# Adaptive-norm transformer layer: bias band read back from DRAM as f16 halves, and FFN weight scales moved ahead of the bias table on VectorE

**Profile.** One profiled execution on the slowest core, in us unless ns is written; L12 is line 12 of the kernel. 1 busy time (PEld: TensorE's weight loads), 2 busy tenths in 40 slices (PEclk: granted clock), 3 DMA queues, 4 the chain that ended last, 5 costly groups with the idle time before them and its releaser, 6 DMA issues.

```text
span 3288.8 us, 67878 instructions
## 1 busy us (share of the span) xinstructions
PE 3150.3 (96%) x22404; PEld 1877.6 (57%) x22404; DVE 2822.5 (86%) x9960; ACT 2137.1 (65%) x3389; POOL 1720.8 (52%) x2104
## 2 busy tenths in 40 slices
PE   4899999999999999999999999999999999999985
PEld 1345565656656565655566555565665556656555
DVE  6678888888988888888888998888889888888865
ACT  2566676666666766666666666766666666666652
POOL 3415555555555555555555555555555555555455
PEclk7899999999999999999999999999999999999997
DMA  8344433334443324444233444332344423244000
GB/s 206 65 78 81 83 77 57 63 69 83 84 85 66 60 59 78 86 83 83 55 64 64 83 86 83 72 60 61 71 84 83 86 59 63 63 79 80 21 23 13
DMA packets 200187, 238.39 MB, mean 72 GB/s; under 512 B 23600, under 2 KB 178640, under 8 KB 199808
## 3 DMA queue, kind: packets, MB, share of 16 engines
q1 hardware_dynamic: 199840, 234.06, 36.9%
HBM read 164.57 MB, written 67.31 MB: 71 GB/s over the span
## 4 chain that ended last, share of the span: by engine, by line
PE 73%; issue 8%; DVE 7%; ACT 7%; POOL 4%; DMA 1%; DVEq 0%; SPq 0%; ACTq 0%; POOLq 0%
PE ps_x L676 21%; PE ps_o L665 11%; PE rings L630 11%; PE rings L647 11%; PE ps_x L704 6%; PE rings L633 4%; ACT probs L819 3%; PE ps_x L711 3%; POOL hidden L1356 2%; PE ps_x L722 1%; DVE scale L1107 1%; ACT tanh L928 1%; ACT magic L847 1%; DVE row_max L1072 1%; DVE hidden L1177 1%
## 5 line engine op out<-in xcount | busy, mean ns | idle before, releaser
L1072 DVE CUSTOM_DVE_ANT_0 rings<-rings,band_z 128x512 f32<-128x512 f32 x2048 | 1415.9, 696 | 98.2 <-issue 95.2
L819 ACT ACTIVATE probs<-rings 128x1024 f32<-128x1024 f32 x1024 | 1048.0, 1023 | 435.9 <-PE rings L633 434.8
L647 PE MATMUL rings<-k_rows,q_rows 120*128 120x512 bf16 x2048 | 789.4, 386 | 26.3 <-DVE row_max L1072 24.4
L630 PE MATMUL rings<-q_rows,k_rows 121*128 121x512 bf16 x2048 | 702.7, 383 | 30.5 <-ACT probs L819 28.0
L633 PEld LDWEIGHTS rings<-rev,band_t 128*128 128x128 f16 x5632 | 409.6, 98 | 289.4 <-issue 0.8
L665 PE MATMUL ps_o<-probs,values 128*32 128x512 f32 x4096 | 545.6, 605 | 0.0
L633 PE MATMUL rings<-rev,band_t 128*128 128x64 f16 x5632 | 500.7, 192 | 0.0
L647 PEld LDWEIGHTS rings<-k_rows,q_rows 120*128 120x128 bf16 x2048 | 197.2, 96 | 493.6 <-DVE row_max L1072 380.7
L1356 POOL TENSOR_TENSOR hidden<-hidden,inv 128x704 f32<-128x704 f32 x128 | 178.4, 1394 | 446.2 <-DVE inv L1111 446.2
L676 PE MATMUL ps_x<-w_gu_h,xq_h 128*128 128x512 f32 (+1 forms) x768 | 356.8, 465 | 1.1 <-DVE xq_l L1117 1.1
L1171 DVE SCALAR_TENSOR_TENSOR tanh<-tanh,ps_x 128x256 f32<-128x256 f32 (+1 forms) x384 | 152.7, 398 | 165.4 <-ACT tanh L928 163.2
(11 more groups left out here) (180 smaller groups left out, 6557.2 us busy)
## 6 DMA issues: line engine op xcount, KB each, us to landing
parts_dram<-parts SPq DMA_DIRECT2D x128, 384.0 KB, 2.6
q_rows<-parts_dram SPq DMA_DIRECT2D x384, 128.0 KB, 5.5
k_rows<-parts_dram SPq DMA_DIRECT2D x384, 128.0 KB, 8.0
mod_rows<-mod_rows_dram SPq DMA_DIRECT2D x32, 640.0 KB, 10.1
x_in<-in_x SPq DMA_DIRECT2D x32, 512.0 KB, 5.3
x_mid<-in_x SPq DMA_DIRECT2D x128, 128.0 KB, 2.0
out<-x_mid SPq DMA_DIRECT2D x128, 128.0 KB, 2.5
k_rows<-band_dram SPq DMA_DIRECT2D x2, 1024.0 KB, 9.5
```

The source lines that it names most:

```text
L630: mm(ps_s[:, bank, :], kr[0:ROW_MAX + 1, h, k0:k0 + P], qr[0:ROW_MAX + 1, h, :], start=True, stop=False)
L647: mm(ps_m[:, bank, :], q_rows[par][0:ROW_MAX, h, j * P:(j + 1) * P], k_rows[par][0:ROW_MAX, h, :], start=True, stop=True).then_inc(mscores ...
L819: A(prob_pair(s, j), ps_s, ACT.Exp).then_inc(exp_done, 1)
L1072: v.tensor_tensor_reduce(ps, ps, band_z[:, bias:bias + S], 1.0, LOWEST, ALU.add, ALU.max, row_max[:, par, 4 * h + j:4 * h + j + 1]).then_i ...
```

**Starting point.**

- time, median of 3 runs: 3291.3 us (3290.97 to 3291.54)
- the profiled execution: 3290.7 us, span 3288.8 us
- TensorE busy: 3150.3 us (96%)
- VectorE busy: 2822.5 us (86%)
- ScalarE busy: 2137.1 us (65%)
- GpSimd busy: 1720.8 us (52%)
- mean granted TensorE clock: 0.982
- HBM read, written: 164.57 MB, 67.31 MB

**Computes.**

```python
mod = (_silu(L0_c) @ L0_wmod).reshape(B, 6, 1, -1)          # sa, ca, ga, sb, cb, gb
h = _layernorm(x, axis=-1) * (1 + ca) + sa
    # attention
    scores = jnp.einsum('bhqd,bhkd->bhqk', q * scale, k)
    position_bias = rel_bias[bucket].transpose(2, 0, 1)[None]  # depends on key - query alone
    scores = scores + position_bias * 8.0
    ctx_out = softmax(scores) @ v @ Wo + bo
x = x + ga * ctx_out
h = _layernorm(x, axis=-1) * (1 + cb) + sb
    # ffn: fp4_linear quantizes x and w in blocks of 16 by max(abs(block)) / 6
    y = fp4_linear(silu(fp4_linear(h, w_gate)) * fp4_linear(h, w_up), w_down)
x = x + gb * y
```

**Change tried.** The band is split on chip: ScalarE writes its f16 rounding (`band_hi`) where it wrote the f32 band, and VectorE writes the remainder in f16 (`band_lo`) beside it, as a new first step of `mod_and_bias_tables`. The store has the same 32 KB, now 16 rows of 512 high and 512 low values. The reads take f16 elements straight into `hank2_half` (high part) and into the two halves of `band_t` (high part, remainder), half as many bytes each; the first of them is now that of `hank2_half`, and none waits for TensorE any more. Three VectorE operations go: the cast to `hank2_half`, the copy into `band_t`, and the subtraction in its upper half. The copies from PSUM into `band_z` become a function of their own, `band_table`, called after `weight_scales`. The store of the band is issued ahead of the load of `q_rows`'s constant rows, and `place_consts` waits for `mrow` instead of the end of the table.

```diff
-        band_sb = o_t[0:H, :]
-        hank1 = flat(k_rows[1]).rearrange("p (h n) -> p h n", h=H)
-        hank2 = wm[:, 0:H * 3 * HALF].rearrange("p (h n) -> p h n", h=H)
+        band_half = o_t[0:H, :].bitcast(F16)
+        band_hi, band_lo = band_half[:, 0:S], band_half[:, S:2 * S]
...
+            sp.wait_ge(su_dve, SD["lo"])
+            sp.dma_start(band_dram.bitcast(F16), band_half).then_inc(band_stored, 16)
             sp.wait_ge(su_act, SA["ind"])
             sp.dma_start(q_rows[0][CR], ind[CR].unsqueeze(1).broadcast_to([P - ROWS_QK, H, S])).then_inc(consts_placed, 16)
-            sp.wait_ge(su_act, SA["band"])
-            sp.dma_start(band_dram, band_sb).then_inc(band_stored, 16)
             sp.wait_ge(band_stored, 16)
-            sp.wait_ge(su_pe, SP_["mod"])
-            vec = band_dram
+            vec = band_dram.bitcast(F16)
+            sp.dma_start(hank2_half, bass.AP(vec.tensor, vec.offset,
+                                             [[1, P], [2 * S, H], [1, 3 * HALF]])).then_inc(band_loaded, 16)
             for half in range(2):
-                sp.dma_start(hank1[HALF * half:HALF * (half + 1)],
-                             bass.AP(vec.tensor, vec.offset, [[1, HALF], [S, H], [1, 2 * P]])).then_inc(band_loaded, 16)
-            sp.dma_start(hank2, bass.AP(vec.tensor, vec.offset,
-                                        [[1, P], [S, H], [1, 3 * HALF]])).then_inc(band_loaded, 16)
+                sp.dma_start(band_t[HALF * half:HALF * (half + 1)],
+                             bass.AP(vec.tensor, vec.offset + S * half,
+                                     [[1, HALF], [2 * S, H], [1, 2 * P]])).then_inc(band_loaded, 16)
...
             def place_consts():
 
-                sp.wait_ge(su_dve, SD["end"])
+                sp.wait_ge(su_dve, SD["mrow"])
...
             pe.wait_ge(qkv_loaded, 80)
+            pe.wait_ge(su_dve, SD["lo"])
...
                 pe.wait_ge(su_act, SA["mod"])
+                pe.wait_ge(band_loaded, 48)
                 for i in range(H // 2):
-                    pe.wait_ge(su_dve, SD["hank"] + (i if i >= 3 else 0))
+                    pe.wait_ge(su_dve, SD["mrow"] + (i - 2 if i >= 3 else 0))
...
-            A(band_sb, setup_b[0:H, 0, :], ACT.Copy).then_inc(su_act, 1)
+            A(band_hi, setup_b[0:H, 0, :], ACT.Copy).then_inc(su_act, 1)
...
                 dve.wait_ge(su_act, SA["rel"])
+                step(v.tensor_tensor(band_lo, setup_b[0:H, 0, :], band_hi, ALU.subtract))
+                mark("lo")
...
                 mark("mrow")
-                dve.wait_ge(band_loaded, 48)
-                step(v.tensor_copy(hank2_half, hank2))
-                mark("hank")
-                step(v.tensor_copy(band_t[:], hank1))
-                step(v.tensor_tensor(band_t[HALF:P], hank1[HALF:P], band_t[HALF:P], ALU.subtract))
+
+            def band_table():
+
                 dve.wait_ge(su_pool, SO["end"])
                 for i in range(H // 2):
...
                     mod_and_bias_tables()
                     weight_scales()
+                    band_table()
```

More of the change, by code:

```diff
@@ L1368 @@
 SA = {"ident": 2, "mod0": 3, "mod": 4, "cols": 5, "band": 6, "rel": 7, "ind": 8}
-SD = {"silu": 2, "scale": 3, "bq": 4, "mrow": 32, "hank": 33, "end": 35 + H // 2}
+SD = {"silu": 2, "scale": 3, "bq": 4, "lo": 5, "mrow": 33, "end": 33 + H // 2}
 SO = {"pads": 2, "end": 3}
```

**Effect.** Change in run time: -0.33%.

The changed kernel takes 3279.72 us (median of 8 runs, 3276.5 to 3283.33) against 3290.77 us (8 runs, 3289.6 to 3291.54) before: ratio 0.9967, 95% interval 0.9956 to 0.9978, so 11 us faster, with 7 to 14.5 us inside the interval. The time of the kernel before lay within 2 us from run to run; that of the changed one is spread over 7 us. The profiled execution of the changed kernel took 3276.5 us (span 3274.6), the fastest of its eight.

What follows compares the result with a forecast made beforehand. VectorE and its waits bound the first 72 us; 16.8 us saved there, less TensorE's products, put the first maximum 13.5 us earlier. Later work, bounded by VectorE then TensorE, stays: 3291.3 - 13.3 = 3278 us, range 3274 to 3284.5.

Steps and rivals of the forecast that it cites:

- That only the first 72 us change, and that the shift reaches the end: The change acts in the first 72 us only; the same work follows, so the shift reaches the end nearly whole.
- The price of the scales and of the table: On VectorE, scales run from about 36.2 to 50.4 us, table copies to 55.1; the first maximum starts at about 58.
- The added subtraction: On VectorE, one subtraction of 16 x 512 is added, about 0.6 us, an estimate.
- That the scales fill the wait for the band: On VectorE, the weight scales fill the wait for the band's read, removing 8.8 us of waiting.
- What TensorE gives back: Behind the table, the first V product (2.07 us) and a score product (about 0.6), hidden by the scales before, become visible.
- The key rows: Replicated key rows, at 60.6 us before, come some 4 us earlier; if packets cost the same, 10.5 us are left.
- The other side: Short unaligned packets slow the reads; key rows and table come over 12 us late, about 3294 us; slower given 0.03.

**Why the prediction was right, and where its sum was off.**

The main cause of the measured gain: the first row maximum waits for one chain on VectorE, and that chain became 12 us shorter (first maximum at 59.8 and 60.1 us in two profiles, 71.8 before), as it no longer waits 8.8 us for the band's reads and no longer spends 8.6 us on casting and subtracting them. Against these 17.4 us stand 1.3 us by which the modulation rows, ahead of them, ended later, 1.2 us more for the weight scales, and 2.7 us of waiting for TensorE. The f16 band, with its earlier store and reads, is enough for all of it: with it alone, and VectorE's old order, the first maximum came 13.1 us earlier. From the first exponential to the last the kernel runs as before (3043.0 us before, 3044.1 and 3043.6 after). Measured over all runs the kernel is 11.1 us faster (3290.77 to 3279.72), 3278 had been forecast, 3274 to 3284.5 as the range.

**That only the first 72 us change, and that the shift reaches the end.** The shift reached the end, and from the first exponential on the kernel kept its pace. But the forecast had the same work follow from 72 us on, bounded by VectorE and then by TensorE, and the stage right behind the first maximum is not bounded by VectorE. VectorE is busy there for 39 to 40 us in every kernel, while the stage, which ends with the first exponential, is not of one length: 56.3 us in one profile of the changed kernel at a granted TensorE clock of 0.77, and 59.9 us in another at 0.70. The kernel before took 59.7 us at 0.70, so the profile at the lower clock gained 11.1 us of span, about what the first maximum gave, and the one at the higher clock 3.1 us more. That the clock is a cause and no bystander was tried: with TensorE kept busy by products that nobody reads, the clock rose to 0.93, the stage fell to 51.9 us and the kernel to 3272.46 us, against 3277.64 for the changed kernel on the same chip. The prediction had no term for the clock; that its range held all the runs is in part luck. The Trainium skill, page "TensorE: Matmul & The Clock Gate", section "What's actually happening", says that the chip's watch over TensorE's activity runs free of the kernel's start, so that the same kernel gets a different stretch of slow matmuls from run to run. The two profiles agree in the effect: the same 101 matmuls took 39.9 us in one and 44.5 in the other. That this watch is the cause is shown by no run here. The stretch behind the last exponential differs too: the same 358 matmuls took 68.1 us at a granted clock of 0.82 and 72.8 at 0.78, and the stretch 114.1 and 117.6 us, the second with TensorE kept busy earlier on. Each of the two stages thus differs by up to 3.6 us between profiles. Whether they make up the full spread of the changed kernel, 7 us (3276.5 to 3283.3), is open, as no trace was taken of a run of it above 3279.6; so is why the kernel before spread by only 2 us.

**The price of the scales and of the table.** The forecast carried the scales over at their old length of 14.2 us and put the first maximum at 58. They took 15.4 us, the modulation rows ended at 36.9 and not 36.2, and the first maximum came at 59.8. This was the mis-sized term. The added subtraction took 0.68 us, near the 0.6 estimated; the modulation rows were late because their last copy took 1.13 us beside GpSimd and not 0.28. The steps of the sum give 57.8 us, which is 14.0 earlier than before; the forecast went on with 13.5 and then 13.3 us and gives no term for the difference. The first maximum came 11.8 to 12.1 us earlier. The scales' length hangs on what GpSimd does beside them: a scaling of 96 elements a partition takes 0.21 us alone and up to 2.5 us beside GpSimd, the subtraction of `w_o_l`, the low part of the output weights, 0.69 or 3.17 us, while the reductions of 1536 elements a partition take 1.75 us in every kernel. With the scales put forward alone, into a stretch in which GpSimd mostly idled, the scales took 10.65 us. With GpSimd's division held back until the scales were done, `w_o_l` fell from 3.17 to 0.69 us and the first maximum came at 57.9 us. The Trainium skill, page "SBUF — State Buffer", section "Who interferes with whom", says that casts and `tensor_scalar` can take a port pair that VectorE shares with GpSimd, and that whoever comes first keeps it for the whole instruction while the other waits; that an operation with two inputs in SBUF contends with a GpSimd instruction that reads SBUF; and that `tensor_reduce` never contends on trn2. The traces agree on each of the four: beside GpSimd the cast to `w_o_h` took 1.29 us and not 0.43, a scaling up to 2.5 and not 0.21, the subtraction 3.17 and not 0.69, ending at 52.3 us, 0.5 us after the division that had begun ahead of it, and the reductions kept their 1.75 us.

**That the scales fill the wait for the band.** The sum took 8.8 us of waiting as removed because the scales stand there now. This step had the mechanism wrong, though the 8.8 us did go: there was nothing left to fill. With the f16 band and the old order, table first, the first table product ran at 37.8 us, right behind VectorE's last modulation row, so the reads, which ended at 44.3 us before, were in by then. The f16 band alone put the first maximum at 58.7 us, a microsecond earlier than with both parts, and took 3279.4 us against 3277.64 (ranges of 3276.7 to 3282.4 and 3276.3 to 3279.6, no difference that these runs can tell). The order alone put it at 63.2 us and took 3280.93 us. So the parts do not add up: each of them removes the same wait, the f16 band by ending the reads sooner and the order by working meanwhile. Where both are made, the 8.8 us are saved once. The f16 band saves the 8.6 us of casts as well, and the order makes the first products of TensorE visible, the next step.

**What TensorE gives back.** The forecast had VectorE stand for the V product and a first score product, 2.07 + 0.6 us. This held: it stands 2.69 us.

**The key rows.** These are the other input of the first score products; they were to come some 4 us earlier than 60.6. In the kernel with the f16 band alone TensorE waited for them until 56.4 us, 4.2 us earlier; in the changed kernel they set nothing.

**The other side.** The way to a slower kernel was that short pieces make the reads slow. They did not make them late: the reads of half the bytes in pieces of 384 and 512 bytes were done by 37.4 us, at least 6.9 us earlier than before. The forecast had them start a little later, but they started 4.2 us sooner (23.0 and 27.25 us), as the store of the band, now ahead of the constant rows in the queue, was issued 1.0 us earlier and landed after 1.6 us instead of 4.8. From their first issue they took at most 14.3 us instead of 17.1. The last of them was issued at 27.7 and took 9 us or more to land, so it was not in before 36.7, and half the bytes did not halve the time: of the early end, 4.2 us come from the start and about 3 from shorter reads. No run kept the f32 band with the early start, so that the start alone would have done is not shown.

**What to carry to other kernels.**

When a change removes a wait in two ways at once, count the wait once, and ask of each part what it saves if the other is there; here the new order that hides a wait gained nothing once the wait was gone, and it uncovered another engine's work. Carry a duration over to a new place only after looking at what the engine that shares its path does there: an operation of 0.21 us was one of up to 2.5 us beside GpSimd. In a stage in which TensorE has gaps (here it was busy for 40 to 45 of 56 to 60 us), its clock is a term of its own, of some microseconds and different from run to run.

**What the runs showed of the hardware that was not expected.**

- Beside GpSimd a VectorE scaling of 128 x 96 took up to 2.5 us instead of 0.21, and a subtraction of 128 x 512 3.17 us instead of 0.69; reductions of 128 x 1536 took 1.75 us in all cases.
- Products whose result nobody reads made the kernel faster, by 5.2 us. In its profile the stage from the first maximum to the first exponential was 4.4 to 8.0 us shorter, at a granted clock of 0.93 instead of 0.77 and 0.70, the first maximum 1.7 to 2.0 us earlier, and the stretch behind the last exponential 3.2 to 3.5 us longer, at 0.78 instead of 0.81 and 0.82.
- Half the bytes in pieces of half the length did not halve the time of the reads: the three reads of f16, 1.84 MB in pieces of 384 and 512 bytes, were in 13.7 to 14.3 us after the first was issued (23.0 to between 36.7 and 37.35), where 3.67 MB of f32 in as many pieces of 768 and 1024 bytes took 17.1 us (27.25 to 44.34).
